# Second layer's query-key products in row-half pairs, and three moved steps in the expert layer between

## Chip, cores and metric

One Trainium2 chip, 8 cores, one launch. Each core has its own 4 of the 32 batches and does the whole network for them; no core talks to another. The metric is the device time in microseconds of the slowest core.

## What is computed

Four blocks follow each other on x (32 batches x 128 tokens x 128 channels), each of them added to x:

```
x = x + L0_xattn(layernorm(x), ctx)   # 16 heads of 64, 77 context rows of 96 channels
x = x + L0_ffn(layernorm(x))          # 16 routed experts, 4 per token, and a shared one
x = x + L1_xattn(layernorm(x), ctx)
x = x + L1_ffn(layernorm(x))          # a small attention and 8 gated experts
```

The change lies in and just ahead of the second, the routed experts:

```
scores = sigmoid(x2 @ gate_w.T)              # 16 experts in 4 groups
# the 2 best groups by the sum of their 2 best, then the 4 best experts in them
combine = 2.5 * topk_w / sum(topk_w)         # at the chosen experts, else 0
routed  = sum_e combine[:, e] * (relu(x2 @ up_w[e].T)**2 @ down_w[e].T)
shared  = relu(x2 @ shared_up.T)**2 @ shared_down.T
```

In the attention layers the kernel folds the two projections of a head into one matrix, Wk Wq^T (96 x 128, "fused"), and multiplies it with the context, which gives keys that meet the normalised tokens directly.

## The kernel before, in words

Every engine has its program written out by hand in one block (TensorE line 402 on, ScalarE 1089 on, VectorE 1441 on, GpSimd 1892 on), in order; semaphores are the only ties between them. A product that must be exact to more than single-pass precision is done by `split3` (lines 80 to 82) as three matmuls of high and low parts. So each product needs its operands twice: ScalarE writes the high part out of PSUM, VectorE or GpSimd subtracts it and writes the low part.

The stretch around the change is `f0()`, which exists once for each engine. It lies between the slots of the first attention (`slot(0, k, x0_fill)`) and those of the second. In it:

- The fused matrices of the second layer are made (`fused`, L484): four products q = 0 to 3, each of four heads and each in a PSUM bank of its own. q = 0 is made in the last slot of the first attention, the others in `f0()`. A head has 64 rows, and odd q use rows 64 to 127, even q rows 0 to 63. The first layer's are made by `fused_pair` (L471), which alternates between the two row halves, one bank each. ScalarE's `fused` (L1112) writes the high parts, VectorE's `fused_lo` (L1532) the low ones.
- The normalised tokens are transposed in two halves (`f0_tokens_T`, L708), copied by ScalarE (`f0_tokens`, L1198), split by VectorE (`f0_tokens_lo`, L1575 and L1577).
- Four key blocks of the second attention (`keys_ahead(p)`, p = 0 to 3, six matmuls each) are made between the up products. Blocks 0 and 2 use PSUM banks 5 and 6, blocks 1 and 3 banks 2 and 3, so block 2 waits for the low part of block 0 (`keys_lo`, L1536), and block 3 for that of block 1.
- `f0_up(i)`, i = 0 to 9, are the hidden units in chunks of 128 (banks 0 and 1 in turn, so it waits for relu i - 2). ScalarE does the relu (L1208) and most squares (L1212), GpSimd the squares 1, 3, 7, 8 and 9 (L1958). GpSimd waits for the router's result before square 7.
- The router runs on VectorE (`router`, L1599 to L1650), some 30 small steps; a key block's low part is put in wherever `between()` stands.
- The gates are transposed (`f0_weight_T`, L731), copied by VectorE (L1677), spread over the hidden rows by a matmul per chunk (`f0_spread`, L743), multiplied in by VectorE (L1683). ScalarE writes the high part of the result (L1216), VectorE (L1671) or GpSimd (L1952) the low part, and `f0_down(i)` accumulates it.
- `values(1, n)` are the second attention's values (three matmuls of 512 columns each).
- `keep_clock(n, b)` (L430) is n matmuls of 512 columns whose result nobody reads.

Of the kernel before, what the change touches and what calls it, by code (L numbers as in the profile page):

```python
# [169 lines left out]
def network(nc, a, out):  # L170
    with ExitStack() as ctx:
# [105 lines left out]
        def bank(b, rows, width, at=0):  # L277
            return ps[0:rows, b * BANK + at:b * BANK + at + width]
# [46 lines left out]
        def values_bank(L, n):  # L325
            if n < (2, 6)[L]:
                return (6, 7)[n] if L == 0 else (5, 6, 0, 1, 2, 3)[n]
            if L == 1:
                return n
            return 7 if n % 2 else 5  # L330
# [87 lines left out]
        def _(pe):  # L418
# [41 lines left out]
                    if c % 4 == 3:  # L460
                        last.then_inc((K["wqT_psum"], K["wkT_psum"])[s], 1)

            def fused_pair(half, b):

                pe.wait_ge(K["wqT_sb"], half + 1)
                pe.wait_ge(K["wkT_sb"], half + 1)
                for i in range(HALF):
                    m = HALF * half + i
                    for odd in range(2):
                        r = slice(DH * odd, DH * (odd + 1))  # L470
                        last = T.matmul(bank(b + odd, CD, P, i * P), wkT[r, m * CD:(m + 1) * CD], wqT[r, m * P:(m + 1) * P],  # L471
                                        start=True, stop=True)
                        if i == HALF - 1:
                            last.then_inc(K["f_psum"], 1)

            def fused(L, q, b):

                half, odd = q // 2, q % 2
                r = slice(DH * odd, DH * (odd + 1))
                pe.wait_ge(K["wqT_sb"], 2 * L + half + 1)  # L480
                pe.wait_ge(K["wkT_sb"], 2 * L + half + 1)
                for i in range(HALF):
                    m = HALF * half + i
                    last = T.matmul(bank(b, CD, P, i * P), wkT[r, m * CD:(m + 1) * CD], wqT[r, m * P:(m + 1) * P], start=True, stop=True)  # L484
                last.then_inc(K["f_psum"], 1)

            def keys(L, p, b):

# [170 lines left out]
            def x0_fill(k, ahead):  # L659
# [30 lines left out]
                if k in WT_BEHIND:  # L690
                    f0_weights_T(WT_BEHIND[k])
                if k == 9:
                    fused(1, 0, 0)
                if k == 8:
                    f0_gate_T()

# [91 lines left out]

            def f0():
                f0_tokens_T(0)  # L790
                fused(1, 1, 1)
                fused(1, 2, 2)
                keys_ahead(0)
                f0_tokens_T(1)
                fused(1, 3, 3)
                f0_logits()
                for i in range(CF - 1):
                    f0_up(i)
                    if i < 3:
                        keys_ahead(i + 1)  # L800

                pe.wait_ge(K["kp_lo"], 8 + 3)
                for n in range(2):
                    values(1, n, values_bank(1, n))
                pe.wait_ge(F["relu"], CF - 1)
                values(1, 2, values_bank(1, 2))
                f0_weight_T()
                f0_up(CF - 1)
                f0_spread(CS)
                f0_spread(CS + 1)  # L810
                for i in range(CS):
                    f0_down(i)
                for i in range(CS + 2, CF + LAG0):

                    if i == CS + 2:
                        pe.wait_ge(F["relu"], CF)
                        values(1, 3, values_bank(1, 3))
                    if i < CF:
                        f0_spread(i)
                    if i >= CS + LAG0:  # L820
                        f0_down(i - LAG0)
                keys_behind(4)
                for pr in range(NPAIR):
                    f0_out(pr)
# [232 lines left out]
            weights_qk_T(0, 0, 0)  # L1057
            warm(1)
            context_T()
            fused_pair(0, 4)  # L1060
            warm(5)
            keys(0, 0, KEYS_AT[0])
            keys(0, 1, KEYS_AT[1])
# [3 lines left out]
            pe.wait_ge(K["kp_lo"], 2)  # L1067
            tokens_T(0, 0)
            keys(0, 3, KEYS_AT[3])
            fused_pair(1, 6)  # L1070
            for k in range(ITEMS + 2):
                slot(0, k, x0_fill)
            f0()
# [16 lines left out]
        def _(act):  # L1090
# [127 lines left out]
            def keys_ahead(p):  # L1218
                keys(1, p, KEYS1_BANK[p])

            def f0():
                f0_tokens(0)
                fused(1, 1, 1)
                fused(1, 2, 2)
                f0_tokens(1)
                keys_ahead(0)
                fused(1, 3, 3)
                f0_sigmoids()
                for i in range(CF - 1):
                    f0_relu(i)  # L1230
                    if i < 3:
                        keys_ahead(i + 1)
                    if i not in SQ_ON_POOL:
                        f0_square(i)
                act.wait_ge(F["sq"], squares_before(CS)[0])
# [201 lines left out]
        def _(dve):  # L1437
# [214 lines left out]
            def f0():  # L1652
                moments(1, 1, (X[0]["x_upd"], NB))
                V.memset(cw2, 0.0).then_inc(F["pairs"], 1)
                fused_lo(1, 0, 0)
                f0_tokens_lo(0)
                normalise(1, 1)
                fused_lo(1, 1, 1)
                fused_lo(1, 2, 2)
                f0_tokens_lo(1)  # L1660
                fused_lo(1, 3, 3)
                ahead = iter(range(4))

# [6 lines left out]
                    dve.wait_ge(F["h_hi"], i + 1)  # L1670
                    V.tensor_tensor(hl0[:, i % RING0S], hidden0(i), hh0[:, i % RING0S].bitcast(F32), ALU.subtract).then_inc(F["h_lo_dve"], 1)  # L1671

                next_keys()
                router(next_keys)
                low(0)
                dve.wait_ge(F["cwT_psum"], 1)
                V.tensor_copy(cwT[:], bank(7, LOW + NE, TOK)).then_inc(F["cwT_sb"], 1)  # L1677
                low(1)
                for i in range(CS, CF):
                    dve.wait_ge(F["bc_psum"], i - CS + 1)  # L1680
# [360 lines left out]
```

## Time and profile before

| | us |
|---|---|
| median of 3 runs (205.32 to 205.64) | 205.44 |
| the profiled execution | 205.14 |
| its span on the slowest core, number 5 | 203.4 |
| spans of all cores | 201.7 to 203.4 |

| engine | busy, us | share of the span |
|---|---|---|
| TensorE (PE) | 191.6 | 94% |
| VectorE (DVE) | 155.2 | 76% |
| ScalarE (ACT) | 130.3 | 64% |
| GpSimd (POOL) | 72.8 | 36% |

The granted TensorE clock is nine tenths or more of full speed in all 40 slices of the span. In the rows below, times are in us from the span's start, PE is the matmuls of TensorE; a name behind "<-" in brackets is what ended the wait of the engine ahead of the row. Two rows of one engine that follow each other overlap a little, as an instruction is issued before the one ahead of it has fully ended: what an instruction takes of its engine is the distance from its start to the next start.

### The profile page before, as it was taken

The numbers are of one execution on the slowest core, as the hardware profiler recorded it, in microseconds if no ns is written. First come the engines' busy times: TensorE is split into PE (matmuls) and PEld (weight loads), VectorE is DVE, ScalarE is ACT, GpSimd is POOL, SyncE is SP. The second block draws the span as 40 slices with busy tenths as digits, with TensorE's granted clock in tenths as the row PEclk, the third lists the DMA queues.
The fourth block names the chain that finished last, engine by engine and source line by source line (L and its number), as shares of the span: only waits on it lengthen the run. The fifth ranks groups of instructions, "written<-read, shape, count | busy, mean of one in ns | idle before, by whom it ended". The sixth has DMA issues, their size and how long they took to land.

```text
span 203.4 us, 3871 instructions; the slowest of 8 cores (201.7 to 203.4 us)
## 1 busy us (share of the span) xinstructions
PE 191.6 (94%) x1376; PEld 157.3 (77%) x1376; DVE 155.2 (76%) x329; ACT 130.3 (64%) x252; POOL 72.8 (36%) x93
## 2 busy tenths in 40 slices
PE   7788989999999998999998999999999999999994
PEld 2477867789989895666875889888998979887773
DVE  0277978787784899886789786774587888999984
ACT  2266947565570679683667886566399789866630
POOL 0012545255240103643406968585200006432220
PEclk9999999999999999999999999999999999999999
DMA  5999741000033000000042203303403008100001
GB/s 85 244 255 210 187 141 49 2 0 5 0 103 106 0 3 0 0 0 2 16 92 83 91 24 94 101 7 103 106 0 104 5 4 231 79 0 2 0 0 52
DMA packets 16565, 13.15 MB, mean 65 GB/s; under 512 B 3625, under 2 KB 14451, under 8 KB 16419
## 3 DMA queue, kind: packets, MB, share of 16 engines
q1 hardware_dynamic: 16547, 12.91, 24.4%
q8 instruction: 11, 0.18, 0.4%
q14 instruction: 7, 0.06, 0.1%
HBM read 12.63 MB, written 0.28 MB: 63 GB/s over the span
## 4 chain that ended last, share of the span: by engine, by line
PE 68%; DVE 15%; ACT 7%; DMA 3%; issue 3%; POOL 2%; SPq 1%; DVEq 0%
PE banks L80 13%; PE banks L81 11%; PE banks L82 11%; PE banks L590 7%; PE banks L560 7%; PE banks L540 6%; DMA ctx_raw<-in_ctx 3%; DVE kp_l L1536 2%; PE banks L484 2%; DVE x_prob L1483 2%; PE banks L651 1%; DVE x_mx L1476 1%; ACT x_pT L1131 1%; DVE f_w_l L1702 1%; PE banks L471 1%
## 5 line engine op out<-in xcount | busy, mean ns | idle before, releaser
L1921 POOL TENSOR_TENSOR x_prob<-x_prob,x_ri 128x308 f32<-128x308 f32 x32 | 21.7, 699 | 26.4 <-DVE x_ri L1491 26.3
L1342 ACT ACTIVATE f_h<-banks,f_cols 128x256 f32<-128x256 f32 (+1 forms) x48 | 24.5, 547 | 6.7 <-PE banks L82 5.9
L1781 DVE TENSOR_TENSOR f_hl<-f_h,f_hh 128x512 fp32r<-128x512 f32 x32 | 22.8, 722 | 3.1 <-ACT f_hh L1349 1.7
L2003 POOL TENSOR_TENSOR f_acc<-f_acc,f_part 128x256 f32<-128x256 f32 (+1 forms) x10 | 11.4, 1141 | 35.2 <-ACT f_acc L1395 19.4
L1131 ACT COPY x_pT<-banks 77x512 f32<-77x512 f32 x32 | 17.1, 582 | 8.0 <-PE banks L540 7.8
L80 PE MATMUL banks<-f_hh,f_w_h 128*128 128x256 f32 (+1 forms) x58 | 20.7, 356 | 1.1 <-POOL f_hl L1952 0.5
L80 PE MATMUL banks<-xh,f_w_h 128*128 128x256 f32 (+1 forms) x58 | 20.4, 352 | 0.6 <-ACT f_h L1208 0.4
L81 PE MATMUL banks<-xl,f_w_h 128*128 128x256 f32 (+1 forms) x58 | 19.3, 334 | 0.0
L81 PE MATMUL banks<-f_hl,f_w_h 128*128 128x256 f32 (+1 forms) x58 | 19.3, 332 | 0.0
L82 PE MATMUL banks<-f_hh,f_w_l 128*128 128x256 f32 (+1 forms) x58 | 19.2, 331 | 0.0
L82 PE MATMUL banks<-xh,f_w_l 128*128 128x256 f32 (+1 forms) x58 | 19.2, 331 | 0.0
L540 PE MATMUL banks<-ident,x_prob 128*77 128x128 f32 x128 | 17.5, 276 | 1.6 <-POOL x_prob L1921 1.4
L560 PE MATMUL banks<-x_pT,v 77*64 77x128 f32 x256 | 17.5, 279 | 0.5 <-ACT x_pT L1131 0.5
L540 PEld LDWEIGHTS banks<-ident,x_prob 128*77 128x77 f32 x128 | 14.5, 147 | 4.1 <-POOL x_prob L1921 3.6
L560 PEld LDWEIGHTS banks<-x_pT,v 77*64 77x64 f32 x256 | 13.6, 136 | 4.1 <-issue 2.1
L590 PE MATMUL banks<-wo,x_oT 128*128 128x128 f32 x128 | 16.5, 280 | 0.0
L1476 DVE TENSOR_REDUCE x_mx<-banks 128x8 f32<-128x616 f32 x16 | 12.5, 784 | 4.5 <-PE banks L82 4.5
L590 PEld LDWEIGHTS banks<-wo,x_oT 128*128 128x128 f32 x128 | 15.1, 192 | 1.0 <-issue 1.0
L80 PEld LDWEIGHTS banks<-f_hh,f_w_h 128*128 128x128 f32 x58 | 10.9, 188 | 6.3 <-issue 2.0
L1489 DVE TENSOR_REDUCE x_rs<-x_prob 128x8 f32<-128x616 f32 x16 | 12.5, 783 | 2.8 <-ACT x_prob L1125 2.7
L1125 ACT ACTIVATE x_prob<-x_prob 128x616 f32<-128x616 f32 x16 | 11.5, 718 | 4.6 <-DVE x_prob L1483 4.5
L1116 ACT CAST kp_h<-banks 128x616 fp32r<-128x616 f32 x16 | 10.8, 677 | 5.0 <-PE banks L82 4.9
(234 smaller groups left out, 491.7 us busy)
## 6 DMA issues: line engine op xcount, KB each, us to landing
raw<-in_L_ffn_W SPq DMA_DIRECT2D x8, 512.0 KB, 4.4
wo<-in_L_xattn_Wo SPq DMA_DIRECT2D x2, 512.0 KB, 7.8
f_gb<-gates_by_expert SPq DMA_DIRECT2D x2, 512.0 KB, 5.6
f_gb<-gates_by_expert SPq DMA_DIRECT2D x1, 1024.0 KB, 8.7
raw<-in_L_xattn_Wv SPq DMA_DIRECT2D x2, 384.0 KB, 6.4
raw<-in_L_xattn_Wq SPq DMA_DIRECT2D x2, 256.0 KB, 5.9
f_h<-in_L_ffn_up_w SPq DMA_DIRECT2D x1, 512.0 KB, 8.5
f_h<-in_L_ffn_down_w SPq DMA_DIRECT2D x1, 512.0 KB, 5.8
```

What stands on the lines that cost most here:

```text
L80: pe.matmul(out, a_hi, b_hi, start=first, stop=False)
L81: pe.matmul(out, a_hi, b_lo, start=False, stop=False)
L82: return pe.matmul(out, a_lo, b_hi, start=False, stop=last)
L540: last = T.transpose(bank(4 + odd, NK, P, m * P), prob[:, j % 3, HALF * odd + m], ident[:])
L560: last = T.matmul(ps[DH * odd:DH * (odd + 1), at:at + P], v[:, b, h * DH:(h + 1) * DH], pT[:, j % 2, HALF * odd + m], start=True, stop=True)
L590: last = T.matmul(bank(WO_BANK[b], P, P), oT[:, c, b % PAIR], wo[L][:, c * P:(c + 1) * P], start=c == 0, stop=c == NCH - 1)
L1131: S_.copy(pT[:, j % 2, HALF * odd:HALF * (odd + 1)].rearrange("k m t -> k (m t)"), bank(4 + odd, NK, BANK)).then_inc(X[L]["t_sb"], 1)
L1342: last = S_.activation(h1[:, s % RING1, hs], bank(s % 2, P, hs.stop - hs.start, hs.start), ACT.Relu, bias=cols[:, c:c + 1])
L1476: x_steps[L].link(V.tensor_reduce(mx[:, j % 2].rearrange("p (o m) -> p o m", o=2), sim_ps(j), AX_X, ALU.max))
L1489: x_steps[L].link(V.tensor_reduce(rs[:, j % 2], prob[:, j % 3], AX_X, ALU.add))
L1781: V.tensor_tensor(hl1[:, b], h1[:, b], hh1[:, b].bitcast(F32), ALU.subtract).then_inc(M["h_lo"], 1)
L1921: G.tensor_tensor(prob[:, j % 3, hs], prob[:, j % 3, hs], ri[:, j % 2, hs].unsqueeze(2).broadcast_to([P, HALF, NK]), ALU.mult).then_inc(X[ ...
```

## The change

- The second layer's four fused products are made by `fused_pair`, which gets the layer as an argument: heads of the even and the odd row half in turn, two banks at a time. The first pair stands where q = 0 stood (the last slot of the first attention), the second where q = 1 and q = 2 stood. `fused` goes from TensorE's program.
- TensorE: two `keep_clock` matmuls ahead of the logits. Key block p = 1 to 3 now follows `f0_up(p)`, where before block p followed `f0_up(p - 1)`: so the second up product comes ahead of block 1. `values(1, 2)` moves from ahead of the gates' transposition to behind the first two spreads.
- ScalarE: the high part of q = 3 ahead of the second half of the tokens; key blocks as on TensorE.
- VectorE: the second half of the tokens is normalised ahead of the first half's low part; the second half's low part comes ahead of the last two fused low parts; the low part of key block 0 moves from ahead of the router to its first gap, and the other three one gap on; the copy of the transposed gates comes ahead of `low(0)`.

```diff
+            def fused_pair(L, half, b):
+                pe.wait_ge(K["wqT_sb"], 2 * L + half + 1)
+                pe.wait_ge(K["wkT_sb"], 2 * L + half + 1)
...
                 if k == 9:
-                    fused(1, 0, 0)
+                    fused_pair(1, 0, 0)
...
             def f0():                                  # TensorE
                 f0_tokens_T(0)
-                fused(1, 1, 1)
-                fused(1, 2, 2)
+                fused_pair(1, 1, 2)
                 keys_ahead(0)
                 f0_tokens_T(1)
-                fused(1, 3, 3)
+                pe.wait_ge(F["xT_sb"], 1)
+                keep_clock(2, 4)
                 f0_logits()
                 for i in range(CF - 1):
                     f0_up(i)
-                    if i < 3:
-                        keys_ahead(i + 1)
+                    if 0 < i < 4:
+                        keys_ahead(i)
...
                     values(1, n, values_bank(1, n))
-                pe.wait_ge(F["relu"], CF - 1)
-                values(1, 2, values_bank(1, 2))
                 f0_weight_T()
                 f0_up(CF - 1)
                 f0_spread(CS)
                 f0_spread(CS + 1)
+                pe.wait_ge(F["relu"], CF - 1)
+                values(1, 2, values_bank(1, 2))
                 for i in range(CS):
                     f0_down(i)
...
                 fused(1, 2, 2)                         # ScalarE
+                fused(1, 3, 3)
                 f0_tokens(1)
                 keys_ahead(0)
-                fused(1, 3, 3)
                 f0_sigmoids()
                 for i in range(CF - 1):
                     f0_relu(i)
-                    if i < 3:
-                        keys_ahead(i + 1)
+                    if 0 < i < 4:
+                        keys_ahead(i)
...
                 fused_lo(1, 0, 0)                      # VectorE
+                normalise(1, 1)
                 f0_tokens_lo(0)
-                normalise(1, 1)
                 fused_lo(1, 1, 1)
+                f0_tokens_lo(1)
                 fused_lo(1, 2, 2)
-                f0_tokens_lo(1)
                 fused_lo(1, 3, 3)
...
-                next_keys()
                 router(next_keys)
-                low(0)
                 dve.wait_ge(F["cwT_psum"], 1)
                 V.tensor_copy(cwT[:], bank(7, LOW + NE, TOK)).then_inc(F["cwT_sb"], 1)
+                low(0)
                 low(1)
```

## Rows read from the trace of the kernel before

**Rows 1.** Page, part 4: share of the chain that ended last, by engine.
```profile
PE 68%; DVE 15%; ACT 7%; DMA 3%; issue 3%; POOL 2%; SPq 1%; DVEq 0%
```

**Rows 2.** Timeline of TensorE: start, us, engine, line, operation, out<-in, count [idle before <-releaser].
```profile
65.21 1.11 PE L484 MATMUL banks<-x_wqT,x_wkT 64*96 64x128 f32 x8
...
68.18 0.41 PE L80 MATMUL banks<-cT_h,fused_h 96*128 96x308 f32 x1
...
75.29 0.31 PE L80 MATMUL banks<-cT_h,fused_h 96*128 96x308 f32 x1
...
76.84 0.39 PE L80 MATMUL banks<-xh,f_w_h 128*128 128x512 f32 x1
...
83.08 0.39 PE L80 MATMUL banks<-wv_h,cT_h 96*77 96x512 f32 x1
...
83.77 0.60 PE L731 MATMUL banks<-ident,x_oT 128*80 128x128 f32 x4
...
85.15 0.73 PE L743 MATMUL banks<-f_cwT,f_pairs 80*128 80x512 f32 x2
...
87.80 0.62 PE L743 MATMUL banks<-f_cwT,f_pairs 80*128 80x512 f32 x2
...
92.09 0.47 PE L80 MATMUL banks<-f_hh,f_w_h 128*128 128x512 f32 x1 [0.46 <-POOL f_hl L1952]
```

**Rows 3.** Timeline of TensorE, a pair of the first layer's products.
```profile
8.83 1.12 PE L471 MATMUL banks<-x_wqT,x_wkT 64*96 64x128 f32 x16
```

**Rows 4.** Timeline of VectorE, from the first fused low part to the router's end.
```profile
66.97 0.69 DVE L1532 TENSOR_TENSOR fused_l<-banks,fused_h 96x512 fp32r<-96x512 f32 x1 [0.22 <-ACT fused_h L1112]
67.58 0.28 DVE L1575 CAST xh<-xT 128x256 fp32r<-128x256 f32 x1
...
68.23 0.60 DVE L1456 TENSOR_SCALAR xn<-x,mv,rstd 128x128 f32<-128x128 f32 x2
...
71.81 0.79 DVE L1536 TENSOR_TENSOR kp_l<-banks,kp_h 128x616 fp32r<-128x616 f32 x1
72.52 0.18 DVE L1599 TENSOR_SCALAR f_ex<-f_ex 128x64 f32<-128x64 f32 x1
...
74.22 0.80 DVE L1536 TENSOR_TENSOR kp_l<-banks,kp_h 128x616 fp32r<-128x616 f32 x1
...
82.28 0.23 DVE L1650 TENSOR_TENSOR x_oT<-f_cw,x_oT 128x64 fp32r<-128x64 f32 x1
```

**Rows 5.** Timeline of ScalarE: second half of the tokens, last key block, relus.
```profile
69.55 0.37 ACT L1198 COPY xT<-banks 128x256 f32<-128x256 f32 x1 [0.68 <-PE banks L708]
...
76.34 0.68 ACT L1116 CAST kp_h<-banks 128x616 fp32r<-128x616 f32 x1 [0.25 <-PE banks L82]
...
77.44 1.08 ACT L1208 ACTIVATE f_h<-banks 128x512 f32<-128x512 f32 x2
```

**Rows 6.** Timelines of GpSimd and VectorE, squares 7 to 9 beside low(0), low(1), first weighting.
```profile
82.59 1.04 POOL L1958 TENSOR_TENSOR x_prob<-x_prob 128x512 f32<-128x512 f32 x1 [3.44 <-DVE x_oT L1650]
83.59 1.49 POOL L1958 TENSOR_TENSOR x_oT<-x_oT 128x512 f32<-128x512 f32 x1
85.78 1.04 POOL L1958 TENSOR_TENSOR x_oT<-x_oT 128x512 f32<-128x512 f32 x1 [0.70 <-ACT x_oT L1208]
...
83.01 1.16 DVE L1671 TENSOR_TENSOR f_hl<-f_h,f_hh 128x512 fp32r<-128x512 f32 x1 [0.51 <-ACT f_hh L1216]
...
85.01 0.68 DVE L1671 TENSOR_TENSOR f_hl<-f_h,f_hh 128x512 fp32r<-128x512 f32 x1
85.68 1.28 DVE L1683 TENSOR_TENSOR f_h<-f_h,banks 128x512 f32<-128x512 f32 x2
```

**Rows 7.** Timelines of GpSimd and VectorE late in the last block, 186.9 to 189.4.
```profile
187.16 1.67 POOL L2003 TENSOR_TENSOR f_acc<-f_acc,f_part 128x512 f32<-128x512 f32 x1 [3.69 <-DVE f_part L1772]
...
186.99 0.68 DVE L1781 TENSOR_TENSOR f_hl<-f_h,f_hh 128x512 fp32r<-128x512 f32 x1
187.59 1.79 DVE L1702 TENSOR_TENSOR f_w_l<-raw,f_w_h 128x512 fp32r<-128x512 f32 x1
```

More of the change, by code:

```diff
@@ L461, in weights_qk_T @@
                         last.then_inc((K["wqT_psum"], K["wkT_psum"])[s], 1)
-            def fused_pair(half, b):
-                pe.wait_ge(K["wqT_sb"], half + 1)
-                pe.wait_ge(K["wkT_sb"], half + 1)
+            def fused_pair(L, half, b):
+                pe.wait_ge(K["wqT_sb"], 2 * L + half + 1)
+                pe.wait_ge(K["wkT_sb"], 2 * L + half + 1)
                 for i in range(HALF):
@@ L474, in fused_pair @@
                             last.then_inc(K["f_psum"], 1)
[L476 to L485, printed above, removed]
             def keys(L, p, b):
@@ L1059, in _ @@
             context_T()
-            fused_pair(0, 4)
+            fused_pair(0, 0, 4)
             warm(5)
@@ L1069, in _ @@
             keys(0, 3, KEYS_AT[3])
-            fused_pair(1, 6)
+            fused_pair(0, 1, 6)
             for k in range(ITEMS + 2):
```

## Prediction

> **What bounds the kernel now.** I read the chain that ended last first, then the timelines of all engines from 65 to 96 us, the stretch that the change touches. Two thirds of the chain are TensorE and the rest is shared out [rows 1], so TensorE saved is time saved only where nothing else ends last. In this stretch something else does, several times. A product of the second layer takes TensorE 1.1 us for 8 recorded matmuls [rows 2]; that is not what the next step waits for. The logits wait for the second half of the tokens (69.55 + 0.37 = 69.92 [rows 5]), the router's 10 us follow on VectorE (72.52 to 82.28 + 0.23 = 82.51 [rows 4]), and beside it the up products wait for ScalarE's relus. Behind the router comes a row of handings-on: transposed gates, spread, weighting, high part, low part, down product. At 92.09 TensorE stands 0.46 us for a low part [rows 2]. All cores show the same sequence with an offset of their own, so I follow core 5 and ask by how much the end of this stretch moves. What follows depends on it.
>
> **The pairs and the second half of the tokens.** A pair of the first layer took 1.12 us for 16 recorded matmuls, one unpaired product 1.11 for 8 [rows 2, 3], so a pair costs what one product did; start to start I take 1.05. That frees up to 2.1 us of TensorE, but the end gets only what the chain behind it lets through. The first pair starts at 65.21 as before, the token transposition keeps its place, the second pair runs from 66.6 to 67.66. Key block 0 then waits for the first fused low part, ready at 66.97 + 0.69 = 67.66 [rows 4]: it starts at 67.70 instead of 68.18 [rows 2]. The second half's transposition follows and the copy with it, 0.48 us earlier: xT at 69.44. The two added keep_clock matmuls cost 0.23 us each (three of 512 columns took 83.77 - 83.08 = 0.69 [rows 2]) and lie in the 0.48 us in which TensorE would wait for that copy: nothing. Without that cover they would cost 0.46.
>
> **VectorE up to the router.** Normalising first costs nothing: it moves within one queue, and its input came at 67.6. A fused low part takes 0.61 from start to start (66.97 to 67.58), a token half 0.65 (67.58 to 68.23) [rows 4]. With xT at 69.44 the rest is 69.47 + 0.65 + 2 x 0.61 = 71.34, and the router starts there instead of at 72.52. So it starts 1.18 earlier, but 0.71 of that (71.81 to 72.52 [rows 4]) is key block 0's low part, which now lies inside it. The gates are done at 71.34 + 9.99 + 0.71 = 82.04, before 82.51: 0.47 earlier.
>
> **The up products.** Key block 0's low part now starts with the router's first gap, 74.22 - 72.52 = 1.70 into it [rows 4]: 73.04 to 73.84. Key block 2 (same banks) waits for it, with the third up product and everything behind queued on TensorE, and starts at 73.90. From a block's first matmul to ScalarE's copy it is 76.34 - 75.29 = 1.05 [rows 2, 5], so that copy starts at 74.95. It and the square behind it take 77.44 - 76.34 = 1.10, a relu 0.50 (two took 1.08, of which the second 0.58 [rows 5]), the last block's copy about 0.57: ScalarE is free for relu 4 at 74.95 + 1.10 + 0.50 + 0.57 = 77.12. TensorE does a block and an up product in 76.84 - 75.29 = 1.55 [rows 2], of which three matmuls of 512 columns make 0.70; so block 2 (0.85), up 3 and block 3 (1.55) and up 4 (0.70, and 0.16 to the end of its last matmul) bring relu 4's input at 77.16. So relu 4 starts at 77.20, where before it was 77.94: 0.74 earlier, despite a wait of about 0.45 for block 0's low part. Relus and squares 4 to 6 follow each other without a gap on ScalarE before, so the last up product ahead of the values and the first two values shift by the same 0.74. The gates' transposition, freed of values(1, 2) ahead of it, starts at 83.08 - 0.74 = 82.34 instead of 83.77 [rows 2], 0.30 after the gates are done: 1.43 earlier.
>
> **Where the 1.43 us go.** The copy of the gates is done and the next VectorE step issued 85.01 - 83.77 = 1.24 after the transposition's start [rows 2, 6]: low(0) at 83.58. GpSimd runs its squares from the moment the gates are done: square 8 came 83.59 - 82.51 = 1.08 after it [rows 4, 6], now from 83.12 to 84.16. Here the rows show what happens. low(0), of two SBUF operands, took 1.16 us when square 7 was running until 82.59 + 1.04 = 83.63, and low(1) only 0.68 with no square in front; square 8, issued at 83.59 behind low(0), took 1.49 instead of 1.04 [rows 6]. One waits for the other: low(0) ended 0.54 after square 7, and square 8 ended at 85.08, so it ran from 84.04, 0.13 before low(0)'s recorded end. Who goes next is seen in the last block [rows 7]: the sum on GpSimd, issued at 187.16 while a low part ran, ended at 188.83, and the weight's low part issued on VectorE right behind that low part took 1.79, until 189.38. The engine that was already waiting got its turn before the other's next step. So low(0), issued at 83.58, waits for square 8 and ends at 84.16 + 0.54 = 84.70. Square 9 was issued 85.78 - 83.77 = 2.01 after the transposition [rows 2, 6], now at 84.35, hence waits and runs from 84.57 to 85.61. low(1), issued at 84.62, waits for that and ends at 85.61 + 0.54 = 86.15, before 85.69.
>
> The Trainium skill's page "SBUF — State Buffer", section "Who interferes with whom", has the rule: VectorE and GpSimd share a pair of ports, and whoever issues first holds it for the whole instruction while the other is fully blocked. By that rule the sum is the one just made, and the trace agrees: 1.16 and 1.79 where 0.68 is the length alone.
>
> **The end of the stretch.** The first weighting starts at 86.08 instead of 85.68 [rows 6], 0.4 later. TensorE, which had the spread at 82.34 + (85.15 - 83.77) = 83.72 [rows 2], does values(1, 2) and down 0 by 85.67 and waits for low(1): down 1 at 86.3, then values(1, 3), then spread 4 at 87.78 against 87.80 [rows 2]. Weighting 4 starts at 88.22, as before. The high part of chunk 3 is 0.4 late, and GpSimd's low part of it, and so down 3; but TensorE stood 0.46 us ahead of 92.09 [rows 2], which takes it up. The last down product comes at +0.02 us. So the profiled execution goes from 205.14 to 205.16, and on the scale of the medians, 0.30 above it, from 205.44 to 205.46. The errors of the parts, some 0.1 each, make 0.25 to either side.
>
> **The rivals.** (1) The squares and low parts miss each other. For low(1) to be ahead of square 9, it must take its turn within 2.01 us of the transposition, which needs the transposition to start 0.57 or more after the gates are done (square 8 ends 1.08 + 1.04 = 2.12 after the gates and low(0) holds on for 0.54 less 0.08; 2.58 - 2.01 = 0.57). I have 0.30; a ScalarE chain 0.3 later or a router 0.3 shorter would do. Then TensorE is the bound: spread 4 comes 87.80 - 85.15 = 2.65 and 0.69 for values(1, 2) after 83.72, at 87.06, 0.74 earlier: 204.7. A wait in part leaves 204.8 to 205.1. For it: 0.30 hangs on two chains with some ten terms; against it: both hang on the same router start, so most errors move both. (2) Slower: the router starts late. VectorE now stands for the second half of the tokens ahead of two fused low parts, the router and key block 0's low part. Each 0.1 us by which xT comes after 69.44 is 0.1 at the end, since gates, block 2 and relus all hang on it. If key block 0 started no earlier than now (68.18), xT would come at 69.92 and the end 0.48 later: 205.9. It is slower by over 0.2% from xT = 69.83 on. If the paired products did not overlap, a pair taking 2.1, it would be about 1.6 later: 207.1; the pair's row speaks plainly against that [rows 3]. (3) The change does what it says and only TensorE's time counts: 2.1 saved less 0.46, 203.8; the waits above speak against it, and I leave it 2 in 100.
>
> **How the numbers follow.** The forecast, no measurable change, gets 0.51; rival 1 0.31, rival 2 0.16, rival 3 0.02. What a measurement of this kernel tells from no change is about 0.2%, 0.41 us: below 205.03 or above 205.85. From rival 1 about 0.29 are under 205.03; of the forecast's spread about 0.02 fall on each side. That makes faster 0.33, same 0.52, slower 0.15. The range from 204.6 to 206.0 takes in rival 1's 204.7 and the milder half of rival 2; the forecast's own is 205.2 to 205.7.
>
> **What would show it.** Right: the 16-matmul pairs in 1.1 us; xT's second half near 69.4, the router's first step near 71.3, gates done near 82.04, transposition near 82.3 (all against a product start of 65.2); low(0) at about 1.1 us and low(1) at about 1.5, and square 9 longer than 1.04; the first weighting later, spread 4 where it was. Wrong: low(1) at 0.68 and spread 4 well under 87.5, which is rival 1; a first router step after 71.8, which is rival 2.

## The result, and the profile after

The kernel before ran at 205.93 us, the changed one at 205.26 (medians of 19 runs each); the ratio is 0.9948 with a 95% interval of 0.9927 to 0.9969. The ratio and its interval go by the fast executions alone, the medians, 0.67 us apart, by all. So it became faster, by 0.5%, some 1.07 us (0.64 to 1.5), where no measurable change was forecast.

The two profiled executions hide this: span 203.4 us and core 5 both times, 205.14 and 205.18 us in all. Core 5 reaches the second layer's first product at 65.21 before [rows 2] and at 66.08 after. That moment lies anywhere between 63.5 and 66.1 on the eight cores of the two runs, and nothing ahead of it was changed. From it to the end of the span, though, it is 138.06 to 138.20 us on all cores before and 137.21 to 137.32 after. So 0.87 us are gained behind it, the same on every core. All times with a plus sign below count from that first product.

The page of the changed kernel, part 1 (busy time) and part 4 (shares of the chain), answering to [rows 1]:

```profile
PE 191.6 (94%) x1378; PEld 155.9 (77%) x1378; DVE 155.0 (76%) x329; ACT 130.3 (64%) x252; POOL 73.9 (36%) x93
...
PE 67%; DVE 15%; ACT 8%; DMA 3%; issue 3%; POOL 2%; SPq 0%; DVEq 0%
```

The sums show nothing. TensorE's timeline of the changed kernel, core 5, answering to [rows 2, 3] (columns as there); its last two rows lie in the last block:

```profile
66.08 1.12 PE L471 MATMUL banks<-x_wqT,x_wkT 64*96 64x128 f32 x16
...
67.50 1.12 PE L471 MATMUL banks<-x_wqT,x_wkT 64*96 64x128 f32 x16
68.74 0.38 PE L80 MATMUL banks<-cT_h,fused_h 96*128 96x308 f32 x1
...
74.92 0.41 PE L80 MATMUL banks<-cT_h,fused_h 96*128 96x308 f32 x1 [0.30 <-DVE kp_l L1525]
...
83.48 0.60 PE L720 MATMUL banks<-ident,x_oT 128*80 128x128 f32 x4
...
84.86 0.74 PE L732 MATMUL banks<-f_cwT,f_pairs 80*128 80x512 f32 x2
...
88.19 0.63 PE L732 MATMUL banks<-f_cwT,f_pairs 80*128 80x512 f32 x2
...
92.49 0.47 PE L80 MATMUL banks<-f_hh,f_w_h 128*128 128x512 f32 x1 [0.48 <-POOL f_hl L1940]
...
97.51 0.60 PE L752 MATMUL banks<-ident,f_yT 128*128 128x128 f32 x4
...
159.94 0.51 PE L917 MATMUL banks<-f_wg,xT 128*128 128x8 f32 x4
...
163.40 0.38 PE L923 MATMUL banks<-ident,f_gates 128*8 128x128 f32 x2
```

The gates' transposition (line 720) comes at +17.40 (83.48 - 66.08; before +18.56), spread 4 (the second row of line 732) at +22.11 (before +22.59), and `f0` ends with the transposition of its result (line 752) at +31.43. The last two rows, the logits of the last block's second chunk and the transposition of their gates, are 3.46 apart. The same three rows of the kernel before, core 5:

```profile
97.12 0.60 PE L763 MATMUL banks<-ident,f_yT 128*128 128x128 f32 x4
...
159.55 0.51 PE L928 MATMUL banks<-f_wg,xT 128*128 128x8 f32 x4
...
163.35 0.38 PE L934 MATMUL banks<-ident,f_gates 128*8 128x128 f32 x2
```

So `f0` ended at +31.91 before: 0.48 gained here. The last two rows were 3.80 to 3.81 apart: some 0.35 more, in code that nobody touched.

VectorE, ScalarE and GpSimd of the changed kernel, core 5, answering to [rows 4 to 6]:

```profile
67.84 0.69 DVE L1521 TENSOR_TENSOR fused_l<-banks,fused_h 96x512 fp32r<-96x512 f32 x1 [0.22 <-ACT fused_h L1101]
...
72.37 0.18 DVE L1588 TENSOR_SCALAR f_ex<-f_ex 128x64 f32<-128x64 f32 x1
74.07 0.80 DVE L1525 TENSOR_TENSOR kp_l<-banks,kp_h 128x616 fp32r<-128x616 f32 x1
...
82.83 0.22 DVE L1639 TENSOR_TENSOR x_oT<-f_cw,x_oT 128x64 fp32r<-128x64 f32 x1
84.12 0.69 DVE L1664 CAST f_cwT<-banks 80x512 fp32r<-80x512 f32 x1 [1.06 <-PE banks L720]
84.73 1.28 DVE L1660 TENSOR_TENSOR f_hl<-f_h,f_hh 128x512 fp32r<-128x512 f32 x2
85.93 1.27 DVE L1671 TENSOR_TENSOR f_h<-f_h,banks 128x512 f32<-128x512 f32 x2
```

```profile
70.09 0.37 ACT L1187 COPY xT<-banks 128x256 f32<-128x256 f32 x1 [0.38 <-PE banks L697]
...
76.08 0.68 ACT L1105 CAST kp_h<-banks 128x616 fp32r<-128x616 f32 x1 [0.83 <-PE banks L82]
...
78.33 0.60 ACT L1197 ACTIVATE f_h<-banks 128x512 f32<-128x512 f32 x1
```

```profile
83.13 1.04 POOL L1946 TENSOR_TENSOR x_prob<-x_prob 128x512 f32<-128x512 f32 x1 [4.25 <-DVE x_oT L1639]
84.13 3.77 POOL L1946 TENSOR_TENSOR x_oT<-x_oT 128x512 f32<-128x512 f32 x2
```

The copy of the gates (line 1664) starts at 84.12, square 8 at 84.13. low(0) and low(1), together 1.28, are not held up at all, while squares 8 and 9 take 3.77 together where two alone take 2.08. By the trace's single records square 8 makes up 2.77 of it, 1.73 more than alone. It was GpSimd that waited, through the copy and both low parts.

### The profile page after: what moved, and what is told of

Same layout as the page of the kernel before. It is cut to its first block, busy times and chain, and to the rows that moved or that the text cites. A ratio compares the mean times of both kernels' runs of the same rounds, so it can differ in the third digit from the quotient of the medians.

```text
span 203.4 us, 3874 instructions; the slowest of 8 cores (200.8 to 203.4 us)
## 1 busy us (share of the span) xinstructions
PE 191.6 (94%) x1378; PEld 155.9 (77%) x1378; DVE 155.0 (76%) x329; ACT 130.3 (64%) x252; POOL 73.9 (36%) x93
## 4 chain that ended last, share of the span: by engine, by line
PE 67%; DVE 15%; ACT 8%; DMA 3%; issue 3%; POOL 2%; SPq 0%; DVEq 0%
PE banks L80 13%; PE banks L82 11%; PE banks L81 11%; PE banks L579 7%; PE banks L549 7%; PE banks L529 6%; DMA raw<-in_L_xattn_Wq 3%; DVE kp_l L1525 2%; PE banks L471 2%; DVE x_prob L1472 2%; DVE x_mx L1465 1%; PE banks L640 1%; DVE fused_l L1521 1%; ACT x_pT L1120 1%; DVE f_w_l L1690 1%
## 5 line engine op out<-in xcount | busy, mean ns | idle before, releaser
L82 PE MATMUL banks<-f_hh,f_w_l 128*128 128x256 f32 (+1 forms) x58 | 19.2, 331 | 0.0
L82 PE MATMUL banks<-xh,f_w_l 128*128 128x256 f32 (+1 forms) x58 | 19.2, 331 | 0.0
```

The source lines that it names most:

```text
L82: return pe.matmul(out, a_lo, b_hi, start=False, stop=last)
```

## Experiments

Two things had to be found: which part of the change gave the 0.48 and why the low parts did not wait, and what gave 0.35 in the last block.

**Which part.** The parts were taken alone and undone one at a time.

Pairs with their order and the clock matmuls only (key blocks and gates as before):

```diff
-                    if 0 < i < 4:
-                        keys_ahead(i)
+                    if i < 3:
+                        keys_ahead(i + 1)
...
+                pe.wait_ge(F["relu"], CF - 1)
+                values(1, 2, values_bank(1, 2))
                 f0_weight_T()
...
-                pe.wait_ge(F["relu"], CF - 1)
-                values(1, 2, values_bank(1, 2))
...
+                next_keys()
                 router(next_keys)
+                low(0)
                 dve.wait_ge(F["cwT_psum"], 1)
...
-                low(0)
                 low(1)
```

> The changed kernel with two of its parts undone: key blocks 1 to 3 follow up products 0 to 2 again and block 0's low part stands ahead of the router; values(1, 2) stand ahead of the gates' transposition again and low(0) ahead of the copy of the gates. What is left is the pairs, the order of normalising and low parts on VectorE and ScalarE, and the two clock matmuls. Times below count from the first of the second layer's query-key products. Kernel before: f0's last result is transposed (first matmul of line 763) at 31.91; changed kernel (there line 752) 31.43. Theory 1 (the pairs bring the second half of the tokens forward and everything hangs on the router behind it): 31.4 to 31.6, so nearly all of the 0.48. Theory 2 (the earlier transposition of the gates and the copy ahead of low(0) bring the gain): 31.8 to 32.0. In the last block, from the first logits of chunk 1 to the transposition of its gates: 3.81 before, 3.46 after; no theory of this stretch says anything on it.

The other two parts on the kernel before (the same lines the other way round, with the products unpaired):

> The kernel before with the other two parts only: key blocks 1 to 3 behind up products 1 to 3, block 0's low part in the router's first gap, the gates transposed ahead of values(1, 2) and their copy ahead of low(0); the products are unpaired as before. Theory 1 (pairs carry the gain): the last transposition of f0 at 31.8 to 32.0 from the first product of the second layer, against 31.91 before. Theory 2 (the moves carry it): about 31.4. The router starts about 0.7 earlier in both and ends at the same time, since block 0's low part has only moved into it.

The changed kernel with the key blocks back in their old places (the lines of `keys_ahead` and `next_keys` in the diff above):

> The changed kernel with the key blocks where they were before: blocks 1 to 3 behind up products 0 to 2, block 0's low part ahead of the router. Theory 1 (the moved key blocks are worth about nothing by themselves): f0's last transposition at 31.4 to 31.6 from the first paired product (31.43 in the changed kernel). Theory 2 (they carry part of the gain): 31.6 to 31.9. Besides, VectorE's program is then one instruction shorter (a wait of a key block's low part that the changed kernel has as an instruction of its own). If a stall of VectorE's instruction supply sits at a fixed place of its stream, the last block has it again: 3.8 from the logits of chunk 1 to the transposition of its gates, where the changed kernel has 3.46. If the stall came from anything else: 3.46.

The changed kernel with the gates back (the rest of that diff):

> The changed kernel with the gates' part undone: values(1, 2) ahead of the gates' transposition, low(0) ahead of the copy of the gates; pairs and key blocks stay. Times count from the first paired product. Theory 1 (TensorE's work behind the gates is the bound, whatever its order, as long as square 8 and square 9 go where they do no harm): the transposition at about 18.1, the last transposition of f0 at 31.4 to 31.6, as in the run of the pairs alone (31.51). Theory 2 (the earlier transposition brings part of the gain): 31.7 to 31.9.

The pairs without turns:

```diff
-                for i in range(HALF):
-                    m = HALF * half + i
-                    for odd in range(2):
+                turns = [(i, odd) for odd in range(2) for i in range(HALF)] if L else [(i, odd) for i in range(HALF) for odd in range(2)]
+                for i, odd in turns:
...
```

> The changed kernel with the second layer's pairs in another order: first the four heads of the even row half, then the four of the odd one; same 16 matmuls, banks and semaphores. Times count from the first of these products. Theory 1 (the turns between the row halves make a pair as short as one product was): a pair takes 2.1 to 2.2 instead of 1.12, the second half of the tokens comes some 1 to 2 later than 4.0, and f0's last transposition (31.43 in the changed kernel, 31.91 before) at 32.4 to 33.5. Theory 2 (the gain comes from the order of the steps, the turns only shorten matmuls that wait anyway): under 31.9.

And the changed kernel without the two matmuls and their wait:

```diff
-                pe.wait_ge(F["xT_sb"], 1)
-                keep_clock(2, 4)
                 f0_logits()
```

> The changed kernel without the wait for the second half of the tokens and the two matmuls ahead of the logits. Theory 1 (they lie in time in which TensorE waits for that copy): nothing changes, the last transposition of f0 at 31.4 to 31.5, granted clock full. Theory 2 (they cost a part of their 0.7): the up products come 0.1 to 0.4 earlier, and with them the transposition of the gates and the end, unless the copy of the gates and square 8 change places.

Measured, on core 5 (a row's start less that of the first product; "squares" and "lows" are the times of squares 8 and 9 and of low(0) and low(1) as the timeline has them, one row where it merges the two, else two rows added up; "lead" is how far the copy of the gates starts ahead of square 8; the kernels with the old gates' order have low(0) ahead of the copy):

| kernel | gates done | transposition | lead | squares | lows | spread 4 | end of f0 | logits to gates |
|---|---|---|---|---|---|---|---|---|
| before | 17.30 | 18.56 | old order | 2.53 | 1.84 | 22.59 | 31.91 | 3.80 |
| changed | 16.97 | 17.40 | 0.01 | 3.77 | 1.28 | 22.11 | 31.43 | 3.46 |
| pairs alone | 16.98 | 18.15 | old order | 2.53 | 1.95 | 22.18 | 31.51 | 3.81 |
| moves alone | 17.46 | 17.89 | 0.01 | 3.78 | 1.28 | 22.59 | 31.90 | 3.48 |
| keys first | 16.97 | 17.43 | -0.02 | 2.12 | 2.40 | 22.69 | 32.00 | 3.81 |
| gates old | 16.98 | 18.07 | old order | 2.53 | 2.11 | 22.09 | 31.41 | 3.45 |
| no turns | 17.85 | 18.25 | 0.03 | 3.76 | 1.28 | 22.97 | 32.27 | 3.46 |
| no clock | 16.98 | 17.39 | 0.03 | 3.76 | 1.28 | 22.10 | 31.41 | 3.46 |

The other seven cores of each run bear this out: on all eight, the end of `f0` lies within 0.1, and the lead has the same sign throughout.

The pairs alone end `f0` at +31.51, the moves alone at +31.90: the pairs bring 0.40 of the 0.48, and the moves nothing by themselves. Undoing the gates' order costs nothing (+31.41), so with the pairs the key blocks are worth up to 0.10 (31.51 - 31.41; some 0.06 as a mean of the eight cores) and the earlier transposition nothing. The clock matmuls cost nothing, as worked out. Timed, the pairs alone have a ratio of 0.9968 (0.9947 to 0.9989), the moves alone 0.9978 (0.9959 to 0.9997), the latter without any gain in the stretch; the last column says why.

Without turns the end of `f0` came at +32.27, 0.84 later, and the whole kernel no longer differed from before (0.9985, 0.9956 to 1.0014): its `f0` ends 0.36 later than before, and the last block's 0.35 makes up for that. Theory 1 holds in kind, but not in its sizes: the second half of the tokens came 0.85 later, not 1 to 2, `f0` ended ahead of the 32.4 expected at the least, and a pair did not take 2.1 to 2.2. TensorE's timeline of that run, core 5:

```profile
65.37 1.63 PE L471 MATMUL banks<-x_wqT,x_wkT 64*96 64x128 f32 x16
...
67.30 1.63 PE L471 MATMUL banks<-x_wqT,x_wkT 64*96 64x128 f32 x16
```

It is 1.63, not twice 1.11. By the single records the first matmul of the odd half starts 0.52 behind the first of the even half, while three of the even half's eight still have to start: the two halves overlap by themselves where they meet. The kernel before had that too between its products 1 and 2.

The row "keys first" was the surprise. With key blocks worth so little, it should have ended near +31.5 and came to +32.00. Its copy of the gates starts 0.02 behind square 8 instead of 0.01 ahead, and lows and squares have changed roles. That is the next question.

**Who goes first.** First the transposition was put off a little, by one matmul of 128 columns.

```diff
+                T.matmul(bank(4, P, P), cT_h[:, 0:P], wv_h[:, 0:P], start=True, stop=True)
                 f0_weight_T()
```

> The changed kernel with one matmul of 128 columns, whose result nobody reads, ahead of the gates' transposition: about 0.06 later, so that the copy of the gates is issued some 0.04 behind square 8, where it was 0.01 ahead of it; the gates are done 0.49 ahead of the transposition, inside the 0.44 to 0.57 in which the prediction's order should hold. Theory 1 (whoever is issued first goes first, down to hundredths): square 8 takes 1.04 instead of 2.77, low(0) ends 0.55 after it (0.9 to 1.0 long), square 9 is issued ahead of low(1) and goes before it, low(1) takes about 1.5; the first weighting comes about 0.9 later than in the run with 0.23 more, and spread 4 at 22.4 to 22.8 where that run had 22.34. Theory 2 (VectorE's row of steps goes first unless square 8 has a clear lead): square 8 takes 2.7 again, spread 4 at 22.1 to 22.2.

VectorE, GpSimd and TensorE of that run, core 5:

```profile
81.99 0.69 DVE L1665 CAST f_cwT<-banks 80x512 fp32r<-80x512 f32 x1 [1.10 <-PE banks L720]
82.60 2.40 DVE L1661 TENSOR_TENSOR f_hl<-f_h,f_hh 128x512 fp32r<-128x512 f32 x2
```

```profile
81.97 1.04 POOL L1947 TENSOR_TENSOR x_oT<-x_oT 128x512 f32<-128x512 f32 x1
83.36 1.09 POOL L1947 TENSOR_TENSOR x_oT<-x_oT 128x512 f32<-128x512 f32 x1 [0.36 <-ACT x_oT L1198]
```

```profile
63.91 1.12 PE L471 MATMUL banks<-x_wqT,x_wkT 64*96 64x128 f32 x16
...
86.61 0.62 PE L732 MATMUL banks<-f_cwT,f_pairs 80*128 80x512 f32 x2
...
95.94 0.60 PE L752 MATMUL banks<-ident,f_yT 128*128 128x128 f32 x4
```

The transposition came 0.04 later, and square 8 ran at once (1.04), low(0) and low(1) took 2.40 instead of 1.28, spread 4 came at +22.70 and the end of `f0` at +32.03: 0.60 us lost to 0.04. This is the meeting that was forecast, low(0) behind square 8, square 9 ahead of low(1), in each step.

With 512 columns instead of 128 (`keep_clock(1, 4)`):

> The changed kernel with one matmul of 512 columns whose result nobody reads, 0.23 us, ahead of the gates' transposition, so that the copy of the gates is issued some 0.2 after GpSimd's square 8 and not 0.01 ahead of it. Changed kernel: square 8 takes 2.77, low(0) and low(1) 0.68 and 0.60 in a row. Theory 1 (whichever of the two engines is issued first goes first): square 8 takes 1.04, low(0) waits for it, 0.9 to 1.3; square 9 is then the one that decides on low(1). Theory 2 (VectorE's unbroken run of steps always goes first): low(0) 0.68 and square 8 again 2.5 or more. The end: later by 0.23 at most, since TensorE, which is the bound behind it, takes the matmul.

```profile
82.76 0.69 DVE L1665 CAST f_cwT<-banks 80x512 fp32r<-80x512 f32 x1 [1.28 <-PE banks L720]
83.37 1.38 DVE L1661 TENSOR_TENSOR f_hl<-f_h,f_hh 128x512 fp32r<-128x512 f32 x2
```

```profile
82.55 1.04 POOL L1947 TENSOR_TENSOR x_oT<-x_oT 128x512 f32<-128x512 f32 x1
84.14 1.50 POOL L1947 TENSOR_TENSOR x_oT<-x_oT 128x512 f32<-128x512 f32 x1 [0.55 <-ACT x_oT L1198]
```

(Both on core 5, VectorE and GpSimd.) Square 8 has 0.21 lead and runs; low(0) waits for it, but only 0.09: by the single records it takes 0.77, where 0.9 to 1.3 was expected. This time low(1) is the earlier one and square 9 waits (1.50). The end of `f0` is at +31.68, 0.25 later, of which the matmul is 0.22 (0.23 at most was expected); ratio 0.9965 (0.9947 to 0.9984).

The other way, a step of the router made twice:

```diff
+                chain.link(V.tensor_copy(cw2[:, :, 0:NE].bitcast(F32R), cw[:]))
                 chain.link(V.tensor_copy(cw2[:, :, 0:NE].bitcast(F32R), cw[:]))
```

> The changed kernel with one step of the router made twice (the rounding copy of the gates), so that the gates and with them squares 7 and 8 come 0.15 to 0.25 later, while the transposition hangs on TensorE (17.40 from the first paired product, 0.43 after the gates) and moves little: 0.20 to 0.30 after the gates, the distance that the prediction had. Theory 1 (first issued goes first, and the copy of the gates counts as the first of VectorE's row): the copy is issued 0.1 to 0.2 ahead of square 8, square 8 takes 2.5 to 2.8, low(0) and low(1) 0.68 each, f0's last transposition at 31.4 to 31.6. Theory 2 (the order that was predicted: the copy from PSUM leaves the way free, square 8 runs beside it, low(0) waits for it): square 8 takes 1.04, low(0) over 0.9 and low(1) about 1.5, the end at 31.8 or later.

VectorE and GpSimd, core 5:

```profile
83.25 0.69 DVE L1665 CAST f_cwT<-banks 80x512 fp32r<-80x512 f32 x1 [0.82 <-PE banks L720]
83.86 1.28 DVE L1661 TENSOR_TENSOR f_hl<-f_h,f_hh 128x512 fp32r<-128x512 f32 x2
```

```profile
82.52 1.04 POOL L1947 TENSOR_TENSOR x_prob<-x_prob 128x512 f32<-128x512 f32 x1 [4.49 <-DVE x_oT L1640]
83.52 3.53 POOL L1947 TENSOR_TENSOR x_oT<-x_oT 128x512 f32<-128x512 f32 x2
```

The gates are done 0.19 ahead of the transposition, nearer than forecast, the copy has 0.27 lead, and square 8 waits as in the changed kernel; `f0` ends at +31.41. So theory 1 holds. Over all kernels with the new order, and all eight cores of each, the sign of the lead decides: 0.01 to 0.27 ahead, and square 8 waits through copy, low(0) and low(1); 0.02 to 0.22 behind, and it runs at once.

That the copy alone keeps square 8 waiting is not shown by this. Another copy out of PSUM in the changed kernel, core 5, leaves a GpSimd product that starts 0.24 behind it alone:

```profile
135.68 0.69 DVE L1485 COPY x_oT<-banks 128x512 f32<-128x512 f32 x1 [0.54 <-PE banks L549]
...
135.92 1.27 POOL L1902 TENSOR_TENSOR f_w_l<-raw,f_w_h 128x512 fp32r<-128x512 f32 x1
```

The other nine such products in this trace take 1.27 to 1.29. There VectorE had nothing ready behind the copy; its next step starts 0.21 after the copy's end. Behind the copy of the gates two low parts stood ready. By the single records VectorE comes to the wait that stands behind both low parts in its program 0.02 after the copy's start, so both had been handed on by then. That this row of steps keeps square 8 out, and not the copy, is argued only: the copies differ in kind, too (the copy of the gates writes fp32r, the other fp32), and in the run with the 128 columns low(1), handed on as early, let square 9 go first.

The version with the step made twice takes the distance off the edge at no cost. It was timed, too:

> The changed kernel with one step of the router made twice, as before, timed in rounds: the gates come 0.24 later, and the copy of the gates has a lead of 0.26 over square 8 instead of 0.01. Theory 1: in the changed kernel 0.01 to 0.03 decide on 0.6 us, and all its profiled cores fall on the good side; then this kernel has the changed kernel's time, ratio 0.993 to 0.996 to the kernel before. Theory 2 (the changed kernel falls on the bad side in part of its runs): this one is faster than the changed kernel by up to 0.3%, ratio under 0.993.

Ratio 0.9955 (0.9932 to 0.9978), the changed kernel's own within the interval. It isn't faster, only safer; no version here beats the changed kernel.

**The 0.35 us in the last block.** VectorE of the kernel before, core 5, and of the changed kernel:

```profile
158.50 0.68 DVE L1702 TENSOR_TENSOR f_w_l<-raw,f_w_h 128x512 fp32r<-128x512 f32 x1
159.96 0.69 DVE L1781 TENSOR_TENSOR f_hl<-f_h,f_hh 128x512 fp32r<-128x512 f32 x1 [0.78 <-PE banks L82]
```

```profile
158.90 0.68 DVE L1690 TENSOR_TENSOR f_w_l<-raw,f_w_h 128x512 fp32r<-128x512 f32 x1
160.01 0.69 DVE L1769 TENSOR_TENSOR f_hl<-f_h,f_hh 128x512 fp32r<-128x512 f32 x1 [0.43 <-ACT f_hh L1338]
```

The idle time before the same low part is 0.78 before and 0.43 after. The product named in the bracket of before (L82) is not the reason: the low part of the changed kernel starts 0.10 ahead of the end of that same product. By the single records the wait ahead of it is passed at 159.57 before, and it starts 0.40 later; in the changed kernel it starts 0.04 later. The trace of before holds 416 executed VectorE instructions, that of the changed kernel 417: a key block's low part stands at another place of the router and needs one wait as an instruction of its own. Pairs alone and keys first have 416 and the long distance of 3.81, all the others of the table 417 and 3.45 to 3.48. So waits that had been satisfied long ago were added to the kernel before: one, at the head of VectorE's part of the last block, as shown, and then three, the other two a few steps behind it.

```diff
             def f1_start():
+                dve.wait_ge(C["ctxT_hi"], 1)
                 f1_maxima(0)
```

> The kernel before with one more VectorE instruction: a wait on a semaphore that was satisfied long ago, at the head of VectorE's part of the last block. In the last block the changed kernel is 0.35 shorter from the first logits of chunk 1 to the transposition of its gates (3.81 before, 3.46 after), though the code there is the same; before, a low part of VectorE starts 0.40 after the last semaphore that it waits for. Theory A (a stall of VectorE's instruction supply, at a fixed place of its instruction stream, which one more instruction shifts): with one wait more the distance is 3.46 or so and the kernel about 0.3 faster. Theory B (it comes from the work or the data movement around it): 3.8 as before and no change of the time.

> The kernel before with three more VectorE instructions (waits that were satisfied long ago, at three places ahead of the last block). Theory A (the stall sits at the 316th instruction that VectorE executes, whatever that is): it moves three instructions ahead, from the low part at line 1781 to the low part of the tokens at line 1749, which then starts about 0.4 after the step ahead of it has ended, where before it started 0.08 ahead of that end; the low part at line 1781 starts within 0.1 of its semaphore, so most of the 0.35 in the last block goes. Theory B (it sits at that low part): 0.40 there as before, and none ahead of line 1749.

With one more: 3.46, and a ratio of 0.9972 (0.9952 to 0.9992) from one instruction that does nothing. With three more: 3.46 as well, but no stall shows anywhere, so it didn't move by three places as theory A had it. Each of these waits costs about 0.07 where it stands (logits at +94.34, +94.41 and +94.56). Four more kernels on that: with the same wait in the fourth item of the first attention, as shown, in four (`2 <= j < 6`) and in eight of its items (`2 <= j < 10`), and behind the stall, ahead of a sum near the end of the last block. The first of them:

```diff
             def maxima(L, j):
+                if L == 0 and j == 3:
+                    dve.wait_ge(C["ctxT_hi"], 1)
```

> The kernel before with one more VectorE instruction early on, a wait satisfied long ago in the fourth item of the first attention, some 120 us ahead of the stall. Theory A (what counts is how many instructions VectorE executes ahead of the stall's place): the stall at line 1781 is gone, 3.46 from the logits of chunk 1 to the transposition of its gates. Theory B (the wait helped by changing the timing just ahead of the last block): the stall of 0.40 stays, 3.81.

> The kernel before with one more VectorE instruction behind the stall's place, near the end of the last block. Theory A (place in the stream): the stall stays, 0.40 and 3.81. Theory C (length of VectorE's whole program): it is gone, 3.46.

> The kernel before with four more VectorE instructions early on (waits satisfied long ago, items 3 to 6 of the first attention). If the stall comes back with a short period (four instructions), it is there again, ahead of line 1749 or line 1781, 0.4 long; otherwise none, 3.46.

> The kernel before with eight more VectorE instructions early on (items 3 to 10 of the first attention). As before: a stall of 0.4 some eight instructions ahead of its place if the place decides with a short period; none, 3.46, if only the one place in the one kernel is unlucky.

One early, 120 us ahead: 3.46. One behind: 3.81, the stall is there. Four early: 3.46. The last kernel came to six more executed instructions (422 in the trace), not eight: 3.46. VectorE, core 5, of the kernel with one early and of that with one behind:

```profile
157.65 0.68 DVE L1704 TENSOR_TENSOR f_w_l<-raw,f_w_h 128x512 fp32r<-128x512 f32 x1
158.76 0.69 DVE L1783 TENSOR_TENSOR f_hl<-f_h,f_hh 128x512 fp32r<-128x512 f32 x1 [0.43 <-ACT f_hh L1349]
```

```profile
158.58 0.68 DVE L1702 TENSOR_TENSOR f_w_l<-raw,f_w_h 128x512 fp32r<-128x512 f32 x1
160.05 0.69 DVE L1781 TENSOR_TENSOR f_hl<-f_h,f_hh 128x512 fp32r<-128x512 f32 x1 [0.78 <-PE banks L82]
```

So it is shown that the number of VectorE instructions ahead of this place decides, not the length of the program and not the timing ahead of it: none more has the stall; one, two (the router step), three, four and six more do not. What the chip does there is argued only. The instruction queue's loads of 8 KB point to the supply of instructions: on core 5 one such load comes 0.6 to 0.8 behind the start of the stalled low part in the kernels with the stall (160.62 before, 0.66 behind), and 1.5 to 2.6 ahead of that low part in those without (158.13 in the changed kernel, 1.88 ahead). That it comes back at some other count, and where, isn't shown.

## Why the prediction missed

- The pairs. Right: 16 matmuls in 1.12, and key block 0 the next to wait. Key block 0 was to start 0.04 after the fused low part's end [rows 4]; it started 0.21 after it (67.84 + 0.69 = 68.53, then 68.74). So the second half of the tokens came 0.33 earlier, not 0.48 (done at +4.38, forecast +4.23, before +4.71).
- The router. Right in kind: first step at +6.29 (forecast +6.13), done at +16.97 (+16.83), both late by the same 0.14 to 0.16.
- The up products. Key block 2 did wait for block 0's low part (74.07 + 0.80 = 74.87, then 74.92). From its start to ScalarE's copy it took 1.16, not 1.05; its first matmul, behind a wait, took 0.41, where the block in [rows 2] that did not wait has 0.31. Relu 4 came at +12.25 (forecast +11.99), the transposition at +17.40 (+17.13), 0.43 after the gates and not 0.30.
- The failed step: "So low(0), issued at 83.58, waits for square 8". It took square 8 as running from the moment it was issued and left the copy of the gates, the step ahead of low(0), out of the contest. The copy starts 0.64 behind the transposition (84.12 - 83.48), so with the forecast's transposition it stood at 82.34 + 0.64 = 82.98, ahead of square 8 at 83.12. The run with the router's step twice shows what follows from such a lead: square 8 waits (2.53 instead of 1.04, by the single record), and low(0) and low(1) do not (1.28 together). In the changed kernel it was 2.77 and 1.28. The forecast's order holds only where the copy comes behind square 8, so for a transposition more than 1.08 - 0.64 = 0.44 after the gates, and less than the 0.57 of rival 1. Two kernels fell into that gap of 0.13, at 0.46, and in them spread 4 came at +22.69 and +22.70 (forecast +22.57). The changed kernel, at 0.43, lies 0.01 outside, and rival 1, which was tied to 0.57 or more, happened from the other side.
- What followed was rival 1's path: TensorE as the bound. From the transposition to spread 4 it is 4.71 (88.19 - 83.48), worked out there as 4.72; only the transposition was 0.27 later than thought, so 0.48 came of 0.74. That the interval of the timed gain (0.64 to 1.5) takes in rival 1's 0.74 is luck: it needs the last block's share. The stall of 0.46 ahead of the last down products stayed as well (92.49, 0.48).
- Not foreseen: 0.35 in the last block, two fifths of the 0.87 that the profile shows. No row of the stretch could have told it; the unexplained wait stood in the trace of before, in a block that the change does not touch.

On who blocks whom, the runs say that the order of issue decides, to 0.02 us. The Trainium skill's page "SBUF — State Buffer", section "Who interferes with whom", has this rule (issue order, not the shape of the operation, decides), and the runs agree. The same section says that a VectorE instruction with at most one SBUF input, outside the two-port modes, does not contend with GpSimd. For the weighting the trace agrees: by the single records of the changed kernel one with a single SBUF input started at 86.53, and square 9, which started at 86.87 beside it, took its 1.04. The copy of the gates has no SBUF input and at 0.69 is no faster than the low parts beside it; still square 8, issued 0.27 behind it and 0.34 ahead of low(0) (83.52 and 83.86), did not run, while in the other order the copy took its 0.69 beside square 8. Whether the copy itself does that, or the two low parts that stand ready behind it, no run here settles, nor why square 8 lost its turn to both low parts when the sum in [rows 7] got its turn between two steps of VectorE.

## What to carry to other kernels

When two engines meet at a shared resource, put every instruction ahead of the meeting on the list, with its issue time, those that seem harmless too; if the lead that decides is smaller than the errors of the terms, both orders are forecasts and want a chance each. Compare traces from a marker just ahead of the change to the end of the span, core by core: here that shows 0.87 us to a tenth where single times scatter by more than one. And look through the trace for waits that no semaphore explains, since an edit anywhere ahead of them can shift them away or bring them in, and its gain is then not the edit's own.

## What the runs showed of the hardware

- One VectorE instruction more, of no use, made the kernel 0.28% faster (0.08 to 0.48%): a stall of 0.40 us at one low part, which no semaphore explains, hangs on the number of instructions ahead of it.
- 0.04 us in one transposition cost 0.60 us at the end of the stretch, by the order of two instructions on two engines that are issued 0.02 apart.
- Products of the two row halves overlap on TensorE even without turns, where one half's matmuls follow the other's: 16 in 1.63 us, against 1.12 with turns and 1.11 for 8 of one half.
- A VectorE copy out of PSUM with two ready low parts behind it kept a GpSimd square waiting that started 0.01 to 0.27 us behind it; another copy out of PSUM, with nothing ready behind it, did not delay a GpSimd product that started 0.24 us behind.
